# Four products in two f16 parts, output gating on GpSimd, query-state decay on ScalarE, and a new order of all engines

**Trace summary.** How to read it: one execution, slowest core, us unless ns; L and a number is a source line. 1 busy time by engine, 2 the same in 40 slices (tenths; PEclk the granted TensorE clock), 3 DMA queues, 4 the chain that set the end, 5 groups by cost and what they waited for, 6 DMA issues and landing times. The chain is left out here.

```text
span 2316.0 us, 70000 instructions
## 1 busy us (share of the span) xinstructions
PE 2143.3 (93%) x24470; PEld 1827.5 (79%) x24470; DVE 1845.5 (80%) x3815; ACT 1592.9 (69%) x3210; POOL 1543.1 (67%) x1042
## 2 busy tenths in 40 slices
PE   6289999999999999999999999999999997688698
PEld 6168888888888888888888888888888886576354
DVE  7658888888888888888888888888888885577798
ACT  2467777777777777777777777777777773466375
POOL 5467677777777777766777777776777773344497
PEclk9989999999999999999999999999999999799799
DMA  6010000000000000000000000000000000333132
GB/s 204 29 33 14 26 25 25 25 25 27 30 30 26 25 25 25 25 25 25 25 25 25 25 25 25 25 25 25 25 25 25 25 27 7 87 109 87 53 88 86
DMA packets 117090, 88.93 MB, mean 38 GB/s; under 512 B 6602, under 2 KB 108114, under 8 KB 117043
## 3 DMA queue, kind: packets, MB, share of 16 engines
q1 hardware_dynamic: 108434, 84.12, 11.9%
q10 hardware_dynamic: 8448, 4.20, 0.6%
q0 software_dynamic: 160, 0.02, 0.0%
HBM read 67.07 MB, written 21.23 MB: 38 GB/s over the span
## 5 line engine op out<-in xcount | busy, mean ns | idle before, releaser
L672 PE MATMUL bank<-arena 128*128 128x128 f32 x7168 | 898.1, 273 | 1.8 <-ACT arena L917 1.5
L672 PEld LDWEIGHTS bank<-arena 128*128 128x128 f32 x7168 | 801.9, 178 | 26.1 <-ACT arena L1006 1.7
L905 ACT ACTIVATE arena<-bank 128x512 f32<-128x512 f32 (+1 forms) x768 | 447.1, 600 | 247.8 <-PE bank L672 164.8
L905 ACT ACTIVATE arena<-bank,wun 128x512 f32<-128x512 f32 x512 | 338.2, 689 | 41.5 <-PE bank L683 37.0
L1336 POOL TENSOR_TENSOR arena<-bI,arena 128x1024 f32<-128x1024 f32 x64 | 152.0, 2375 | 225.7 <-DVE arena L1220 225.7
L691 PE MATMUL bank<-arena 128*128 128x64 f16 x5632 | 248.7, 193 | 20.0 <-DVE arena L1207 12.4
L691 PEld LDWEIGHTS bank<-arena 128*128 128x128 f16 x5632 | 217.1, 98 | 57.1 <-DVE arena L1207 47.8
L700 PE MATMUL bank<-ident,arena 128*128 128x128 f32 x1536 | 226.2, 277 | 13.2 <-DVE arena L1182 6.3
L700 PEld LDWEIGHTS bank<-ident,arena 128*128 128x128 f32 x1536 | 178.6, 143 | 39.6 <-DVE arena L1182 6.5
L1323 POOL TENSOR_TENSOR rsc<-rsc,mhalf 128x8 f32<-128x8 f32 x64 | 104.7, 1636 | 152.2 <-DVE rsc L1177 152.2
L1280 POOL TENSOR_TENSOR arena<-arena,maskbd 128x512 f16<-128x512 f16 x128 | 147.9, 1156 | 86.0 <-ACT arena L990 86.0
(11 more groups left out here) (284 smaller groups left out, 5175.5 us busy)
## 6 DMA issues: line engine op xcount, KB each, us to landing
alb<-scratch_al SPq DMA_DIRECT2D x64, 512.0 KB, 3.8
arena<-in_L_attn_x SPq DMA_DIRECT2D x8, 512.0 KB, 3.8
scratch_hT<-arena ACTq DMA_DIRECT2D x16, 256.0 KB, 7.2
hT<-scratch_hT SPq DMA_DIRECT2D x64, 64.0 KB, 3.5
xt<-in_L_attn_x SPq DMA_DIRECT2D x64, 64.0 KB, 1.7
scratch_xp<-xpt SPq DMA_DIRECT2D x64, 64.0 KB, 1.6
arena<-in_L_attn_x SPq DMA_DIRECT2D x16, 256.0 KB, 2.9
arena<-scratch_xp SPq DMA_DIRECT2D x16, 256.0 KB, 3.4
```

The costliest lines, as they stand in the source:

```text
L672: ins = mm(ps(name, f)[:, j * P:j * P + P], lhs(h), rhs(h), start=(j == 0), stop=(j == HH - 1), skip_group_check=True)
L905: a_.activation(hh(dst, f), ps(name, f), func, scale=scale).then_inc(read(name), 1)
```

**Timings so far.**

- time, median of 3: 2316.41 us (2315.86 to 2317.76)
- profiled execution: 2318.02 us, span 2316.0 us
- TensorE (PE) busy: 2143.3 us, 93%
- its weight loads (PEld): 1827.5 us, 79%
- VectorE (DVE): 1845.5 us, 80%
- ScalarE (ACT): 1592.9 us, 69%
- GpSimd (POOL): 1543.1 us, 67%
- granted TensorE clock, 600 to 1,600 us: 1.00 of full speed

**Task.**

```python
q = l2norm(silu(h @ Wq)); k = l2norm(silu(h @ Wk)); v = silu(h @ Wv)       # per head
beta = sigmoid(h @ Wb); alpha = exp(-exp(A_log) * softplus(h @ Wa + dt_bias))
def step(S, (q_t, k_t, v_t, a_t, b_t)):
    S = S * a_t
    delta = (v_t - k_t @ S) * b_t
    S = S + outer(k_t, delta)
    return S, (q_t @ S) * scale
o = rms_norm(o) * o_norm_w * silu(h @ Wg);  attn = o @ Wo
x = x + attn;  m = rms_norm(x);  x = x + square(relu(m @ W_fc)) @ W_proj
x = x + top-2 mixture of 8 experts on layernorm(x)
```

**Change tried.** Transposed keys and queries and the state are kept in a high and a low f16 part, scaled by powers of two (the queries also by their weights' scale), and G, QK, KS and QS are sums of three f16 products per head. ScalarE writes the high parts, VectorE the low parts of keys and queries, GpSimd the low part of the state. The gating of the output (`on`) goes from VectorE to GpSimd. The decay of the query-state product goes from VectorE's `Oe` to ScalarE's `QSe`. All five engines' orders and the order of the PSUM banks (not shown) are new. Left out of the diff here: the constants that undo the scales, and waits of the first stage.

```diff
+KSC = 64.0
+QSC = 2.0 ** -4
...
-            khT = [cutd() for _ in range(2)]
-            qT = [cutd() for _ in range(2)]
+            khT, qT = ([[cutd(F16) for _ in range(2)] for _ in range(2)] for _ in range(2))
...
+            S16 = [cutd(F16) for _ in range(2)]
...
+                    def split_heads(name, f, lhs, rhs):
+
+                        claim(pe, name, tau, f)
+                        for j in range(HH):
+                            h = f * HH + j
+                            for i, (l, r) in enumerate(((0, 0), (0, 1), (1, 0))):
+                                ins = mm(ps(name, f)[:, j * P:j * P + P], col(lhs[l])(h), col(rhs[r])(h),
+                                         start=(j == 0 and i == 0), stop=(j == HH - 1 and i == 2), skip_group_check=True)
+                        ins.then_inc(made(name), 1)
...
                     def G(f):
                         if Bs:
                             pe.wait_ge(read("KT"), at("KT", b, f))
-                            heads("G", f, col(khT[p]), col(khT[p]))
+                            split_heads("G", f, khT[p], khT[p])
 
                     def QK(f):
                         if Bs:
                             pe.wait_ge(read("KT"), at("KT", b, f))
                             pe.wait_ge(read("QT"), at("QT", b, f))
-                            heads("QK", f, col(khT[p]), col(qT[p]))
+                            split_heads("QK", f, khT[p], qT[p])
...
                     def KS(f):
                         if C:
-                            wait(pe, read("SU"), at("SU", c - 1, f))
+                            wait(pe, sem("Slo"), upto(c - 1, f))
                             if isinstance(c, int) and c == 0:
-                                pe.wait_ge(sem("state0"), 4)
-                            heads("KS", f, col(khT[q]), col(St))
+                                pe.wait_ge(sem("state0"), 6)
+                            split_heads("KS", f, khT[q], S16)
 
                     def QS(f):
                         if C:
-                            wait(pe, read("SU"), at("SU", c - 1, f))
-                            heads("QS", f, col(qT[q]), col(St))
+                            wait(pe, sem("Slo"), upto(c - 1, f))
+                            if isinstance(c, int) and c == 0:
+                                pe.wait_ge(sem("state0"), 6)
+                            split_heads("QS", f, qT[q], S16)
...
                     UL(0)
                     KS(0)
                     X(1)
+                    project("Q", 0, 0)
                     project("K", 0, 1)
                     TL(1)
                     UL(1)
                     QK(0)
                     X(2)
+                    sub(0)
+                    project("K", 1, 1)
                     KS(1)
+                    sub(1)
                     TL(2)
+                    QK(1)
                     UL(2)
-                    QK(1)
+                    sub(2)
                     X(3)
-                    sub(0)
                     project("V", 0, 2)
-                    sub(1)
+                    sub(3)
                     UL(3)
-                    project("K", 1, 1)
-                    project("V", 1, 2)
+                    QT(0)
+                    OT(0)
+                    sub(4)
                     DA(0)
+                    QS(0)
                     DA(1)
-                    QS(0)
+                    project("Q", 1, 0)
                     RS(0)
+                    sub(5)
                     RS(1)
-                    OT(0)
-                    sub(2)
                     DB(0)
+                    OT(1)
+                    sub(6)
+                    DB(1)
                     QS(1)
-                    project("Q", 0, 0)
-                    sub(3)
-                    DB(1)
                     PD(0)
-                    OT(1)
                     PD(1)
-                    sub(4)
                     SU(0)
-                    sub(5)
-                    project("Q", 1, 0)
-                    QT(0)
-                    sub(6)
                     KT(0)
+                    SU(1)
+                    QT(1)
                     KT(1)
                     project("GT", 0, 3)
-                    QT(1)
                     project("GT", 1, 3)
-                    SU(1)
+                    project("V", 1, 2)
                     UB(0)
                     attend()
...
-                    def take(name, t, f, dst, func=ACT.Copy, scale=1.0):
+                    def take(name, t, f, dst, func=ACT.Copy, scale=1.0, done=None):
                         act.wait_ge(made(name), at(name, t, f))
-                        a_.activation(hh(dst, f), ps(name, f), func, scale=scale).then_inc(read(name), 1)
+                        a_.activation(hh(dst, f), ps(name, f), func, scale=scale).then_inc(done or read(name), 1)
...
                     def KTe(f):
                         if A:
                             wait(act, made("KS"), at("KS", a - 2, f))
-                            take("KT", a, f, khT[q])
+                            take("KT", a, f, khT[q][0], scale=KSC, done=sem("KT_high"))
 
                     def QTe(f):
                         if A:
                             wait(act, made("QS"), at("QS", a - 2, f))
-                            take("QT", a, f, qT[q])
+                            take("QT", a, f, qT[q][0], scale=qscale[:, 0:1], done=sem("QT_high"))
 
...
                     def QSe(f):
                         if C:
                             wait(act, made("OT"), at("OT", c - 1, f))
-                            take("QS", c, f, Ob)
+                            act.wait_ge(sem("cur"), c + 1)
+                            act.wait_ge(made("QS"), at("QS", c, f))
+                            for j in range(HH):
+                                h = f * HH + j
+                                ins = a_.activation(hv(Ob)[:, h, :], ps("QS", f)[:, j * P:j * P + P], ACT.Copy,
+                                                    scale=cur[q][:, H + h:H + h + 1])
+                            ins.then_inc(read("QS"), 1)
+
+                    def Shie(f):
+                        if C:
+                            act.wait_ge(read("SU"), at("SU", c, f))
+                            a_.copy(hh(S16[0], f), hh(St, f)).then_inc(sem("Shi"), 1)
...
                     high_n(1)
+                    Qt(0)
                     Te(1)
                     Kt(0)
+                    ksq(0)
+                    Tpe(0)
                     Ue(1)
+                    Kt(1)
+                    Tpe(1)
+                    Te(2)
+                    ksq(1)
+                    Tpe(2)
+                    Ue(2)
                     R16e(0)
-                    Te(2)
-                    Ue(2)
-                    Tpe(0)
+                    Tpe(3)
+                    Ue(3)
                     R16e(1)
-                    Tpe(1)
-                    Ue(3)
                     Vt(0)
                     D16e(0)
+                    QTe(0)
+                    Tpe(4)
                     D16e(1)
-                    Kt(1)
+                    OTe(0)
+                    Tpe(5)
+                    QSe(0)
+                    Qt(1)
+                    QSe(1)
+                    OTe(1)
+                    high_h()
+                    KTe(0)
+                    Shie(0)
+                    KTe(1)
+                    QTe(1)
+                    qsq()
+                    UBe(0)
                     Vt(1)
-                    ksq(0)
-                    ksq(1)
-                    Tpe(2)
-                    QSe(0)
-                    high_h()
-                    Tpe(3)
-                    OTe(0)
-                    QSe(1)
-                    Qt(0)
-                    Tpe(4)
-                    OTe(1)
-                    Tpe(5)
-                    Qt(1)
-                    QTe(0)
-                    qsq()
-                    KTe(0)
-                    QTe(1)
-                    UBe(0)
-                    KTe(1)
+                    Shie(1)
                     UBe(1)
                     GTt(0)
                     GTt(1)
...
-                            for j in range(HH):
-                                h = f * HH + j
-                                ins = v.scalar_tensor_tensor(hv(Ob)[:, h, :], hv(Ob)[:, h, :], cur[q][:, H + h:H + h + 1],
-                                                             ps("PD", f)[:, j * P:j * P + P], ALU.mult, ALU.add)
-                            ins.then_inc(read("PD"), 1)
+                            v.tensor_tensor(hh(Ob, f), ps("PD", f), hh(Ob, f), ALU.add).then_inc(read("PD"), 1)
+
+                    def khl(f):
+                        if A:
+                            dve.wait_ge(sem("KT_high"), upto(a, f))
+                            v.scalar_tensor_tensor(hh(khT[q][1], f), ps("KT", f), KSC, hh(khT[q][0], f), ALU.mult, ALU.subtract
+                                                   ).then_inc(read("KT"), 1)
+
```

(71 more changed lines are left out.)

**Effect.** Faster: a run takes 2.4% less time than it did.

| | before | after |
|---|---|---|
| time, median | 2316.24 us (4 runs) | 2261.26 us (2260.09 to 2261.77, 4 runs) |
| span of the profiled execution | 2316.0 us | 2259.3 us |
| stage, mean of 59 in the loop | 28.33 us | 27.37 us |
| TensorE, VectorE, ScalarE, GpSimd busy | 93, 80, 69, 67% | 90, 86, 76, 86% |

The ratio is 0.9761, with a 95% interval of 0.9744 to 0.9778: faster, by 55 us. The stage is read off the scan, which runs once per tile: the fifth and the last stand at 219.74 and 1891.48 us before, at 218.84 and 1833.40 after, 59 stages apart. 59 times 0.97 us is 57 us; the drain behind the last scan took 4.5 us more, the feed-forward part 3 us less.

What follows compares the result with a forecast made beforehand. TensorE was taken to bound the tile loop: a 28.5 us stage less 2.4 gives 26.1, plus about 1 of waits 27.1. Saving 1.4 us over some 62 stages, 87 us, gave 2229 us, range 2165 to 2315.

Steps and rivals of the forecast that it cites:

- That TensorE bounds the loop before: Tile loop, 600 to 1,600 us: TensorE busy 991 of 1,000 us, VectorE 823, ScalarE 747, GpSimd 711.
- 0.30 us saved per half product, eight times: G, QK, KS and QS on TensorE: 0.97 us falls to 0.67 per half, 2.4 us a stage.
- TensorE's floor: TensorE's own time per stage in the tile loop, expected to fall from about 28.5 to 26.1 us.
- VectorE at 24.6 us: VectorE per stage: gains four low parts, loses the gating, output add in two wide instructions; 23.5 becomes about 24.6 us.
- ScalarE would fit: ScalarE per stage: two casts and six more instructions should fit into its 7.2 us free.
- GpSimd at 24.5 us: GpSimd per stage: gains gating and low state, each as wide as a 2.1 us row; 20.3 becomes 24.5 us.
- One microsecond of waits on TensorE's floor, 27.1 us: Tile loop: waits among engines in fixed orders add about 1 us to 26.1, a stage of 27.1 us.
- GpSimd's late low state and the sums: GpSimd's low state, last in its order, still has to wait for the sums of keys and outputs.
- 1.4 us saved per stage, 87 us: Tile loop: stage falls from about 28.5 to 27.1 us, over some 62 stages, 87 us in all.
- The strongest way to the other side, six of GpSimd's 8.3 us of waits left: GpSimd: 6 us of waits beside 24.5 of work, stage 30.5 us, kernel about 2440; chance of slower 0.21.

**Why the prediction was right on the time, and which of its terms were off.**

The main cause: four products of TensorE got shorter, and TensorE had been full. Three f16 products per head take 0.67 us per half in place of 0.97. With f32 products put back in the new order the kernel took 2301.0 us and TensorE was busy 999.7 of 1,000 us; with the split it took 2261.3, so the split is worth 40 us and the new orders with the two moves the remaining 15. TensorE's weight loads fell from 24.7 to 22.7 us a stage; the stage fell from 28.33 to 27.37. About half of what TensorE saved was lost again, because TensorE stopped being the only limit: with one product per head in place of three, another 3.5 us of weight loads off the stage (22.7 to 19.3), the kernel only went from 2261.3 to 2250.2 us.

What holds the stage now is two loops of nearly equal length. The first is GpSimd's own order: its work rose from 20.2 to 26.6 us of a stage of 27.37, it waits another 0.4 us for VectorE's sum of the output, which itself needs GpSimd's square, and gaps of up to 0.13 us between its instructions make up the rest. The second runs through GpSimd, TensorE and VectorE. From the square of the output to the second half of the block-diagonal of N GpSimd needs 12.56 us, this 0.4 us included (1021.57 to 1006.83 of the next stage, with 27.3 us added). TensorE waits for two results of that stretch: KS (L688) for the low state (L1379) in every stage, and right behind it the first step of the small inverse (L748) for the block-diagonal in 14 of some 36 stages:

```profile
1003.19 0.84 PE L688 MATMUL bank<-arena 128*128 128x128 f16 x12 [0.28 <-POOL arena L1379]
...
1006.89 0.20 PE L748 MATMUL bank<-identp,ident 128*128 128x64 f16 x1
```

From that start (L748, 1006.89) TensorE and VectorE need 14.55 us to the end of the output add at 1021.44, which the square needs. The two stretches and two hand-offs of 0.06 and 0.13 us are 27.3 us, the stage. Any full round adds up to the stage; that this one closes is seen by the waits, and that GpSimd is ready for the square at the same 1021.44 shows how close the two loops are.

Two loops of equal length are why shortening one brings little. GpSimd's low part of N and the power of the keys' norms lie outside of the 12.56 us, so shortening them relieves the first loop only: half the low part, 0.99 us less, brought 3 us of time, and half the scan, which took 1.07 us off the power, brought nothing; in both GpSimd then waited for others. One product per head relieves the second loop only: it brought 11 us, with GpSimd still busy 976 of 1,000 us. The half low part and one product per head together brought 25.

Point by point:

- That TensorE bounds the loop before: right, 991 of 1,000 us, and 999.7 with f32 products in the new order.
- 0.30 us saved per half product, eight times: right in the rows (0.97 to 0.67). TensorE's floor was put at 26.1 us: its busy time after is 26.5 a stage (968 us in 36.5 stages).
- VectorE at 24.6 us: 24.7. ScalarE would fit: 23.2 us, it does.
- GpSimd at 24.5 us: this term was mis-sized, it is 26.6. The gating took 2.37 us, not 2.1, the low state 2.3, and 1.9 us came from where the sum did not look: the power of the keys' norms rose from 1.64 to 3.55 us, since in the new order it runs beside VectorE's scan. With the scan halved it took 2.49 us. The Trainium skill, "SBUF — State Buffer", section "Who interferes with whom", states that a VectorE instruction with two SBUF inputs and a GpSimd instruction that reads SBUF block each other until the first is done; the trace agrees, with the scan (two inputs) ahead of the power, and with VectorE's small sum of two inputs at 0.81 us behind GpSimd's low part, 0.17 us where GpSimd had ended earlier.
- One microsecond of waits on TensorE's floor, 27.1 us: the stage is 27.37. That the waits would lie with GpSimd's late low state and the sums was right as far as it went; the gate and the block-diagonal belong to it too. That the stage came so close was in part luck: GpSimd's own order, which the sum had at 24.5 us and far from the limit, happens to be as long as TensorE's floor with its waits.
- 1.4 us saved per stage, 87 us: the stage before was taken as 28.5 us, by dividing 1,000 us by 35 whole tiles; it is 28.33. With 27.37 after, 0.97 us by 59 stages is 57 us. The forecast of 2229 us was 32 us too low, 2261 lies in its range.
- The strongest way to the other side, six of GpSimd's 8.3 us of waits left: it did not come. GpSimd waits for less than 1 us a stage; its work moved into the former gaps.

What stays open: with one product per head and half the low part of N the stage was 26.97 us with no engine full. The trace has KS waiting 0.5 us for the low state there, and TensorE 1.3 us for ScalarE's copies of the growing inverse, but no run shortened those copies. What the new orders and each of the two moves bring by themselves was not run either.

**What to carry to other kernels.**

When the full engine gets lighter, look at what the others' gaps were made of and add up the work that goes into them: here the engine with the most idle time became as full as the one that was relieved, and half of the saving went there. An engine that works in fixed order and hands over several results late in its round closes a loop with whoever waits for any of them. Where its own order is as long as that loop, neither shortening one of the two nor cutting one hand-off shows much, so both are to be changed in one trial. A stage's length is read from the distance of many repeats of one instruction, not from a count in a window.

**What the runs showed of the hardware.**

- Two kinds of VectorE instruction with two inputs in SBUF, the scan and a sum of 128x8, and GpSimd's instructions held each other up here, in both directions: GpSimd's power of 128x8 took 3.55 us beside a scan of 2.28, 2.49 beside one of 1.21, and 1.64 before the change; VectorE's sum took 0.17 us alone, 0.81 and 1.01 us where a GpSimd instruction was under way, and ended with it. The one held up shows as long and busy, not as waiting. It costs GpSimd 1.9 us a stage; halving the scan moved the time by 1 us, the other way, which is within noise.
- A VectorE instruction of 128x8 with one tensor input and two factors per partition (L1214) took 0.73 us after the change and 0.28 before; it ends within 0.03 us of GpSimd's L1393, which was under way (1025.36 and 1025.33).
- GpSimd's f32 product of two different tiles of 128x1024 took 2.37 us (the gating), where a tile by itself (L1358) or by a factor per head (L1351) took 1.90.
